# Expert blocks of layer 1 cut into pieces of 128 rows, and a block's rows sent for ahead of its weights

## The chip, the cores and the metric

The kernel runs on one core of a Trainium2 chip. A core has five engines with instruction streams of their own: TensorE (PE, matmuls into PSUM; its weight loads are listed as PEld), VectorE (DVE), ScalarE (ACT), GpSimd (POOL) and SyncE (SP, which here only issues DMAs). They synchronise by semaphores, and each works through its own list in order. The metric is device time in microseconds (us), lower is better.

## The reference

32 sequences of 256 tokens of width 128 pass two layers. Each layer adds an attention branch and a mixture of experts, both of the normalised input:

```python
# layer 0, per token row x (8 experts, top 2, F = 256)
topk_w, topk_idx = top_k(softmax(x @ gate_w), 2); topk_w /= sum(topk_w)
y = sum_k topk_w[k] * ((silu(x @ w_gate[e_k]) * (x @ w_up[e_k])) @ w_down[e_k])
# attention over the heads of one token, and a shared expert, are added to it

# layer 1 (14 experts, top 2, F = 256)
hh  = gelu(x @ w1[e] + b1[e])
out = hh @ w2[e] + b2[e]
moe = w0 * out[e_0] + w1 * out[e_1]
result = clip(x + moe, -100, 100)
# beside it a chain per sequence: conv, norm, q/k/v, two running means, norm, gelu MLP
```

Everything is float32. Each of the 8192 tokens goes to two experts of each layer, so a layer has 16384 (token, expert) rows.

## The kernel before, in words

The tokens are held as 16 chunks of 512. The experts work by sorted rows. For a group of chunks (a *route*) VectorE ranks the tokens by expert (`route`, `place`) and writes each token's two row numbers into `pos_u` and, for each block, its expert's number into `table`. GpSimd then scatters the token rows into a DRAM buffer `xs` (`scatter`, one indirect DMA for 128 rows, line 820), in which every expert's rows begin at a multiple of the block size. There are five routes: r0 and r1 (layer 0, eight chunks each), r2 (layer 1, chunks 0 to 7), r3 (chunks 8 to 12) and r4 (chunks 13 to 15).

A *block* is 256 rows (BT) of one expert. The program is static, so a route has as many blocks as any distribution could need: 39, 39, 45, 33 and 25. For a block:

- SyncE reads the expert's number from `table` (line 744) and sends for the weights into one of four slots of `w_ring` (layer 0: lines 749 and 751; layer 1: w1, w2, b1 and b2, lines 754 to 760), after the down projection of the block four before has freed the slot; then it sends for the rows, `xb` (line 766, three buffers), after the transposes of the block three before. Weights and rows of all blocks stand in one queue, in this order.
- TensorE transposes the rows (`x_block`, line 847, called bx in the order), multiplies by w1 (`gate_block`, line 923, bg), in layer 0 also by the up weights (line 931, bu), and by w2 (`down_block`, lines 948 for the bias b2 and 953, bd). ScalarE copies the transposed rows (line 1139), applies silu or gelu (lines 1144, 1148; in layer 1 one instruction for 128 of the 256 hidden features, with the bias b1), copies the result (1157) and sends it to `ys`.
- When all blocks of a route are stored, GpSimd gathers two result rows per token (`gather`, line 833) and VectorE adds them with their weights (`mix`).

Layer 0's attention (one chunk after the other, mostly VectorE) and layer 1's chains (pairs of chunks, TensorE, ScalarE and VectorE in turn) run beside the blocks. All engines but SyncE get their order from `plan()`: it simulates the stages with costs (us) and a due place `at` for each, and at each step takes, of the stages of an engine that are ready, the one with the lowest `at`. Blocks have due places spread evenly between the two numbers of `BLOCKS_AT`. SyncE and DMAs are not among its engines. In its order for TensorE before the change, all blocks of r3 stand ahead of the logits of r4, the last attention chunk's transposes stand after 26 of r3's 33 gates, and the ranks that release the scatter of r3 after 42 of r2's 45 gates.

GpSimd's order is written by hand: scatters r0 and r1, gathers of r0 (chunks 0 to 7), scatter r2, gathers of r1, scatter r3, gathers of r2, scatter r4, gathers of r3 and r4.

Of the kernel before, what the change touches and what calls it, by code (L numbers as in the profile page):

```python
# [15 lines left out]
P = 128  # L16
D = 128
# [27 lines left out]
BT = 2 * P  # L45


def block_count(layer, chunks):
    return (2 * CHUNK * len(chunks) + EXPERTS[layer] * (BT - 1)) // BT

# [11 lines left out]
BLOCKS = 64  # L62
assert max(SEG_BLOCKS) <= BLOCKS
# [45 lines left out]
def w_loads(block):  # L109

    return 2 if block < SEG_BASE[2] else 4
# [121 lines left out]
def plan():  # L233
# [222 lines left out]
def two_layers(nc, x, small, narrow, cols, wgu0, wd0, w1, w2, out):  # L456
# [8 lines left out]
    with ctx:  # L465
# [31 lines left out]
        starts = {n: sb("starts%d" % n, [P, E1, n]) for n in sorted({TILES * len(chunks) for _, chunks, _ in ROUTES})}  # L497
        ident = sm[:, S_ID:S_ID + D]
        inv_count = sm[:, S_COUNT:S_COUNT + SEQ]
        idle = sb("idle", [P, 160])  # L500
# [3 lines left out]
        table = sb("table", [1, ALL_BLOCKS], I32)  # L504
# [11 lines left out]
        w_ring = sb("w_ring", [P, W_RING, 3 * F])  # L516
        b1_ring = sb("b1_ring", [P, W_RING, HALVES])
        b2_ring = sb("b2_ring", [3, W_RING, D], BF16)
# [163 lines left out]

        def bias(at, n):
# [29 lines left out]
        def _(sp):  # L713
# [26 lines left out]
            for r, (layer, chunks, slab) in enumerate(ROUTES):  # L740
                sp.wait_ge(routed, r + 1)
                for j in range(SEG_BLOCKS[r]):
                    b = SEG_BASE[r] + j
                    e = sp.value_load(table[0:1, b:b + 1], min_val=0, max_val=EXPERTS[layer] - 1)
                    slot = b % W_RING
                    if b >= W_RING:
                        sp.wait_ge(dn_done, b - W_RING + 1)
                    if layer == 0:
                        sp.dma_start(w_ring[:, slot, 0:2 * F], wgu0[:, bass.ds(e, 1), :].squeeze(1))\
                            .then_inc(w_loaded[slot], 16)  # L750
                        sp.dma_start(w_ring[:, slot, 2 * F:3 * F].rearrange("p (f d) -> p f d", d=D),
                                     wd0[:, bass.ds(e, 1), :, :].squeeze(1)).then_inc(w_loaded[slot], 16)
                    else:
                        sp.dma_start(w_ring[:, slot, 0:F], w1[:, bass.ds(e, 1), :].squeeze(1))\
                            .then_inc(w_loaded[slot], 16)
                        sp.dma_start(w_ring[:, slot, 2 * F:3 * F].rearrange("p (f d) -> p f d", d=D),
                                     w2[:, bass.ds(e, 1), :, :].squeeze(1)).then_inc(w_loaded[slot], 16)
                        sp.dma_start(b1_ring[:, slot, :], b1_dram[:, bass.ds(e, 1), :].squeeze(1))\
                            .then_inc(w_loaded[slot], 16)
                        sp.dma_start(b2_ring[:, slot, :], b2_dram[:, bass.ds(e, 1), :].squeeze(1))\  # L760
                            .then_inc(w_loaded[slot], 16)
                    if j == 0:
                        sp.wait_ge(scattered[r], 2 * TILES * len(chunks) * 16)
                    if b >= XB_RING:
                        sp.wait_ge(xbT_filled, b - XB_RING + 1)
                    sp.dma_start(xb[:, b % XB_RING, :, :],
                                 xs[slab][j * BT:(j + 1) * BT, :].rearrange("(t p) d -> p t d", p=P))\
                        .then_inc(xb_loaded[b % XB_RING], 16)
# [10 lines left out]
        def _(pool):  # L779
# [26 lines left out]
            for mask in starts.values():  # L806
                nc.gpsimd.memset(mask[:, :, 1:], 1.0)
# [829 lines left out]
```

## Time and profile before

| | us |
|---|---|
| median of 3 runs | 1402.96 |
| lowest, highest run | 1401.47, 1404.55 |
| profiled execution, its own time | 1406.68 |
| profiled execution, span from first to last instruction | 1404.9 |
| mean granted TensorE clock | 0.89 of full speed |

Busy shares of the whole span are PE 79%, DVE 78%, ACT 48%, POOL 43%. Such shares are averages over stages with different limits: what binds in a stage is read from a view of that stage. In the views, "out<-in" names what an instruction writes and reads, L953 is line 953 of the kernel, and "A <- B" in a list of waits means that A stood idle until B was done. SPq is SyncE's queue. M, A and C are PSUM banks of the blocks, of attention and of the chains.

### The profile page before, as it was taken

The page shows a single profiled execution, that of the slowest core. Times are in us where ns is not written, and L with a number is a line of the kernel's source. Part 1 is how long each engine was busy: PE and PEld are TensorE (multiplying, and loading weights), DVE is VectorE, ACT ScalarE, POOL GpSimd, SP SyncE. Part 2 cuts the span into 40 slices and gives each one's busy share as a digit, 9 for nine tenths or more (in the row PEclk, how much of TensorE's full clock was granted, in tenths as well). Part 3 has the DMA queues.
Part 4 walks back from the last instruction along what each step waited for, and adds up shares of the span by engine and source line. Part 5 has one row for each costly group of instructions (what it writes and reads, how often), then busy time and mean ns, then how long its engine had stood idle before and what let it go on. Part 6 is the DMA issues. An engine that isn't in the chain of part 4 may idle for free.

```text
span 1404.9 us, 19062 instructions
## 1 busy us (share of the span) xinstructions
PE 1103.5 (79%) x5629; PEld 810.1 (58%) x5629; DVE 1099.7 (78%) x2116; ACT 673.0 (48%) x1424; POOL 610.1 (43%) x539
## 2 busy tenths in 40 slices
PE   4852689999988897777554989897578987899991
PEld 3542477776676774545431767576446666566760
DVE  6699599999889999998997789798888885553123
ACT  3350355445445644453333586766344744484550
POOL 4277788205363300000778874000787720772005
PEclk9965899999999999877686999998779998899996
DMA  9611476555474310000111645342226651153362
GB/s 327 278 46 47 121 232 188 164 173 165 146 223 134 110 50 8 1 0 0 47 44 55 173 134 148 102 122 84 68 81 190 170 157 42 63 140 106 107 184 64
DMA packets 203604, 164.85 MB, mean 117 GB/s; under 512 B 36430, under 2 KB 182222, under 8 KB 203374
## 3 DMA queue, kind: packets, MB, share of 16 engines
q1 hardware_dynamic: 137118, 104.33, 25.3%
q0 software_dynamic: 16384, 33.59, 8.1%
q10 hardware_dynamic: 50000, 25.73, 6.2%
q8 instruction: 46, 0.75, 0.2%
q14 instruction: 56, 0.46, 0.1%
HBM read 104.54 MB, written 59.01 MB: 116 GB/s over the span
## 4 chain that ended last, share of the span: by engine, by line
PE 46%; POOL 16%; DVE 10%; issue 8%; DMA 8%; ACT 7%; SPq 4%; POOLq 0%; ACTq 0%; DVEq 0%
POOL xs L820 14%; PE M L953 9%; PE M L923 7%; DMA xb<-xs 7%; PE M L931 3%; PE M L847 3%; PE A L982 2%; PE C L1080 2%; PE C L888 2%; PE C L847 2%; PE C L1059 2%; POOL rows L833 2%; PE A L1012 1%; DVE att_work L1446 1%; ACT xn_all L1113 1%
## 5 line engine op out<-in xcount | busy, mean ns | idle before, releaser
L820 POOL DMA_INDIRECT xs<-xn_all,pos_u x256 | 304.8, 1191 | 487.4 <-DVE pos_u L1389 410.6
L833 POOL DMA_INDIRECT rows<-ys,pos_u x256 | 290.3, 1134 | 284.4 <-DMA ys<-yb 161.3
L953 PE MATMUL M<-w_ring,act_b 128*128 128x128 f32 x1448 | 210.2, 290 | 8.6 <-ACT xbT L1139 8.6
L923 PE MATMUL M<-xbT,w_ring 128*128 128x256 f32 x724 | 197.5, 397 | 12.3 <-ACT xbT L1139 12.2
L953 PEld LDWEIGHTS M<-w_ring,act_b 128*128 128x128 f32 x1448 | 184.1, 196 | 38.1 <-issue 24.4
L923 PEld LDWEIGHTS M<-xbT,w_ring 128*128 128x128 f32 x724 | 133.4, 200 | 43.8 <-issue 16.3
L1442 DVE TENSOR_TENSOR att_work<-att_work 128x2048 f32<-128x2048 f32 x64 | 144.8, 2286 | 0.1
L1463 DVE TENSOR_TENSOR att_work<-att_work 128x2048 f32<-128x2048 f32 x64 | 144.9, 2283 | 0.0
L1446 DVE TENSOR_REDUCE att_work<-att_work 128x256 f32<-128x2048 f32 x64 | 144.1, 2277 | 0.0
L1472 DVE TENSOR_REDUCE att_work<-att_work 128x128 f32<-128x2048 f32 x64 | 142.6, 2250 | 0.0
L1157 ACT COPY yb<-M 128x256 f32<-128x256 f32 x181 | 67.3, 372 | 151.6 <-PE M L953 150.8
L847 PE MATMUL M<-sm,xb 128*128 128x128 f32 x362 | 76.4, 294 | 73.9 <-DMA xb<-xs 73.3
L1148 ACT ACTIVATE act_b<-M,b_ring 128x256 f32<-128x256 f32 x206 | 86.3, 470 | 66.1 <-PE M L923 66.0
L847 PEld LDWEIGHTS M<-sm,xb 128*128 128x128 f32 x362 | 46.2, 147 | 119.6 <-DMA xb<-xs 105.5
L847 PE MATMUL C<-sm,chain_work 128*128 128x128 f32 x192 | 37.5, 336 | 75.0 <-ACT chain_work L1215 39.1
L1139 ACT COPY xbT<-M 128x256 f32<-128x256 f32 x181 | 67.2, 371 | 59.6 <-PE M L847 58.9
L931 PE MATMUL M<-xbT,w_ring 128*128 128x256 f32 x312 | 82.9, 389 | 5.1 <-DVE act_b L1417 5.0
L847 PEld LDWEIGHTS C<-sm,chain_work 128*128 128x128 f32 x192 | 27.5, 172 | 83.3 <-ACT chain_work L1215 43.1
L1489 DVE SCALAR_TENSOR_TENSOR xn_all<-rows,w_pair,xn_all 128x128 f32<-128x128 f32 x128 | 36.5, 347 | 39.3 <-DMA rows<-ys,pos_u 38.7
L1417 DVE TENSOR_TENSOR act_b<-act_b,M 128x512 f32<-128x512 f32 x78 | 53.2, 682 | 16.8 <-PE M L931 15.5
L1144 ACT ACTIVATE act_b<-M 128x512 f32<-128x512 f32 x78 | 46.6, 597 | 37.7 <-PE M L923 37.0
L982 PE MATMUL A<-wqkv,att_work 128*128 128x384 f32 x128 | 59.1, 547 | 5.4 <-DVE att_work L1432 3.9
(259 smaller groups left out, 1995.4 us busy)
## 6 DMA issues: line engine op xcount, KB each, us to landing
w_ring<-w SPq DMA_DIRECT2D x206, 128.0 KB
xb<-xs SPq DMA_DIRECT2D x181, 128.0 KB
ys<-yb ACTq DMA_DIRECT2D x181, 128.0 KB
w_ring<-wgu SPq DMA_DIRECT2D x78, 256.0 KB
xs<-rows SPq DMA_DIRECT2D x20, 640.0 KB, 9.7
w_ring<-wd SPq DMA_DIRECT2D x78, 128.0 KB
x_all<-x SPq DMA_DIRECT2D x8, 512.0 KB, 12.0
xs<-xn_all,pos_u POOLq DMA_INDIRECT x256, 2.2
```

Source lines behind the costliest of these rows:

```text
L820: pool.indirect_dma_start(xs[group], bass.IndirectOffsetOnAxis(ap=pos_u[:, s, t:t + 1], axis=0), xn_all[:, t, :], None).then_inc(scattered ...
L833: pool.indirect_dma_start(rows[:, n % ROWS_RING, t, s, :], None, ys[r], bass.IndirectOffsetOnAxis(ap=pos_u[:, s, at:at + 1], axis=0))\
L847: last = nc.tensor.transpose(bank[:, t * P:(t + 1) * P], tile, ident)
L923: last = nc.tensor.matmul(M1[:, f * BT:(f + 1) * BT], w_ring[:, slot, f * P:(f + 1) * P], xbT[:, b % 2, :], start=True, stop=True)
L931: last = nc.tensor.matmul(M2[:, f * BT:(f + 1) * BT], w_ring[:, slot, F + f * P:F + (f + 1) * P], xbT[:, b % 2, :], start=True, stop=True)
L953: last = nc.tensor.matmul(bank[:, t * D:(t + 1) * D], act_b[:, b % 2, f, t * P:(t + 1) * P], w_ring[:, slot, 2 * F + f * D:2 * F + (f + 1) ...
L982: nc.tensor.matmul(bank[:, 0:QKV], xT[:, t * P:(t + 1) * P], wqkv[:, :], start=True, stop=False)
L1148: last = nc.scalar.activation(act_b[:, b % 2, f, :], M1[:, f * BT:(f + 1) * BT], ACT.Gelu, bias=b1_ring[:, b % W_RING, f:f + 1])
L1442: made[t % 2] = L.mark(v.tensor_tensor(prod[t % 2], q, k, ALU.mult))
L1446: summed[t % 2] = L.mark(v.reduce_sum(score[:, t, :, :], prod[t % 2], axis=AX.X))
L1463: made[t % 2] = L.mark(v.tensor_tensor(prod_v[t % 2], p, w, ALU.mult))
L1472: summed[t % 2] = L.mark(v.reduce_sum(att[:, t, :].rearrange("p (h d) -> p h d", d=DH), prod_v[t % 2], axis=AX.X))
```

## The change

Layer 1 gets pieces of 128 rows (`PIECE`), and every expert's rows are rounded up to a multiple of 128 instead of 256. A block is still 256 rows, but in layer 1 it is a pair of pieces (`PIECES`), each with an expert number and weights of its own; a weight slot grows by a third to hold two sets. With less rounding the static block counts of r2, r3 and r4 become 39, 27 and 19. TensorE's gate is one matmul per half of the hidden features and piece, 128 columns wide, the down projection takes each half of the rows with its piece's weights, and ScalarE's gelu is one instruction per half and piece. SyncE reads two numbers and sends two sets of weights and biases for a block of layer 1. In both layers the order of SyncE's queue changes: the weights of a route's first two blocks go ahead, then for each block its rows and after them its weights. The three masks `starts` become one buffer that GpSimd refills for the next route ahead of a scatter, with VectorE waiting for it; `BLOCKS` grows from 64 to 80.

```diff
+PIECE = (BT, P)
+PIECES = (1, 2)

 def block_count(layer, chunks):
-    return (2 * CHUNK * len(chunks) + EXPERTS[layer] * (BT - 1)) // BT
+    pieces = (2 * CHUNK * len(chunks) + EXPERTS[layer] * (PIECE[layer] - 1)) // PIECE[layer]
+    return -(-pieces // PIECES[layer])
...
-    return 2 if block < SEG_BASE[2] else 4
+    return 2 if block < SEG_BASE[2] else 4 * PIECES[1]
...
-                p.stage("ACT", "blocks", ("ba", b), 0.62 if layer == 0 else 0.85, at, ("PE", ("bg", b)),
+                p.stage("ACT", "blocks", ("ba", b), 0.62 if layer == 0 else 1.1, at, ("PE", ("bg", b)),
...
+        def weights(slot, layer, piece):
+            return w_ring[:, slot, piece * 2 * F:(piece * 2 + 3 - layer) * F]
...
+            def load_weights(r, j):
+                layer, b = ROUTES[r][0], SEG_BASE[r] + j
+                slot = b % W_RING
+                if b >= W_RING:
+                    sp.wait_ge(dn_done, b - W_RING + 1)
+                for s in range(PIECES[layer]):
+                    at = PIECE_BASE[r] + j * PIECES[layer] + s
+                    e = sp.value_load(table[0:1, at:at + 1], min_val=0, max_val=EXPERTS[layer] - 1)
+                    to = weights(slot, layer, s)
...
+                        sp.dma_start(to[:, 0:F], w1[:, bass.ds(e, 1), :].squeeze(1)).then_inc(w_loaded[slot], 16)
+                        sp.dma_start(to[:, F:2 * F].rearrange("p (f d) -> p f d", d=D),
+                                     w2[:, bass.ds(e, 1), :, :].squeeze(1)).then_inc(w_loaded[slot], 16)
+                        sp.dma_start(b1_ring[:, slot, s, :], b1_dram[:, bass.ds(e, 1), :].squeeze(1))\
                             .then_inc(w_loaded[slot], 16)
+                        sp.dma_start(b2_ring[:, slot, s, :], b2_dram[:, bass.ds(e, 1), :].squeeze(1))\
+                            .then_inc(w_loaded[slot], 16)
+
+            def load_rows(r, j):
+                b = SEG_BASE[r] + j
+                if j == 0:
+                    sp.wait_ge(scattered[r], 2 * TILES * len(ROUTES[r][1]) * 16)
+                if b >= XB_RING:
+                    sp.wait_ge(xbT_filled, b - XB_RING + 1)
+                sp.dma_start(xb[:, b % XB_RING, :, :],
+                             xs[ROUTES[r][2]][j * BT:(j + 1) * BT, :].rearrange("(t p) d -> p t d", p=P))\
+                    .then_inc(xb_loaded[b % XB_RING], 16)
+
+            for r in range(len(ROUTES)):
+                sp.wait_ge(routed, r + 1)
+                for j in range(2):
+                    load_weights(r, j)
+                for j in range(SEG_BLOCKS[r]):
+                    load_rows(r, j)
+                    if j >= 2:
+                        load_weights(r, j)
...
+            def mark_starts(r):
+                mask = starts_of(r)
+                nc.gpsimd.memset(mask[:, :, 1:], 1.0)
+                nc.gpsimd.memset(mask[:, :, 0:1], 0.0).then_inc(constants, 1)
...
             def scatter(r):
                 pool.wait_ge(placed, r + 1)
+                if r + 1 < len(ROUTES) and r >= 1:
+                    mark_starts(r + 1)
...
                 for f in range(HALVES):
-                    last = nc.tensor.matmul(M1[:, f * BT:(f + 1) * BT], w_ring[:, slot, f * P:(f + 1) * P],
-                                            xbT[:, b % 2, :], start=True, stop=True)
+                    for s in range(PIECES[layer]):
+                        last = nc.tensor.matmul(M1[:, f * BT + s * n:f * BT + (s + 1) * n],
+                                                weights(slot, layer, s)[:, f * P:(f + 1) * P],
+                                                xbT[:, b % 2, s * n:(s + 1) * n], start=True, stop=True)
...
                     for f in range(HALVES):
-                        last = nc.scalar.activation(act_b[:, b % 2, f, :], M1[:, f * BT:(f + 1) * BT], ACT.Gelu,
-                                                    bias=b1_ring[:, b % W_RING, f:f + 1])
+                        for s in range(2):
+                            last = nc.scalar.activation(act_b[:, b % 2, f, s * P:(s + 1) * P],
+                                                        M1[:, f * BT + s * P:f * BT + (s + 1) * P], ACT.Gelu,
+                                                        bias=b1_ring[:, b % W_RING, s, f:f + 1])
...
+                if r >= 2:
+                    dve.wait_ge(constants, r)
...
-                L.link(v.tensor_scalar(int_e[:, 0, 0:e], cum[:, :, n - 1], float(BT - 1), None, ALU.add))
+                L.link(v.tensor_scalar(int_e[:, 0, 0:e], cum[:, :, n - 1], float(PIECE[layer] - 1), None, ALU.add))
...
+                m = SEG_PIECES[r]
+                L.link(v.tensor_tensor(memory.past[0:1, 0:m, :],
+                                       sm[0:1, S_IOTA:S_IOTA + m].unsqueeze(2).to_broadcast([1, m, e]),
+                                       ends[0:1, :].unsqueeze(1).to_broadcast([1, m, e]), ALU.is_ge))
```

## Rows read from the trace of the kernel before

**Rows 1.** The page, chain that ended last: shares by engine, by line.

```profile
PE 46%; POOL 16%; DVE 10%; issue 8%; DMA 8%; ACT 7%; SPq 4%; POOLq 0%; ACTq 0%; DVEq 0%
POOL xs L820 14%; PE M L953 9%; PE M L923 7%; DMA xb<-xs 7%; PE M L931 3%; PE M L847 3%; PE A L982 2%; PE C L1080 2%; PE C L888 2%; PE C L847 2%; PE C L1059 2%; POOL rows L833 2%; PE A L1012 1%; DVE att_work L1446 1%; ACT xn_all L1113 1%
```

**Rows 2.** Windows: length; PE, PEld, DVE, ACT, POOL busy us (instructions); granted clock; DMA share, GB/s.

```profile
156.00:330.00 174.00, 160.94 (x896) 125.82 (x897) 160.62 (x134) 88.78 (x171) 83.51 (x66) 0.98 0.62 182
766.00:981.00 215.00, 192.34 (x1056) 142.13 (x1057) 174.25 (x346) 137.31 (x297) 75.83 (x66) 0.94 0.46 127
1041.00:1172.00 131.00, 115.08 (x622) 83.57 (x622) 100.68 (x223) 69.51 (x165) 73.59 (x64) 0.94 0.58 162
1226.00:1364.00 138.00, 131.50 (x663) 91.28 (x663) 45.78 (x172) 82.09 (x192) 38.32 (x40) 0.99 0.48 135
```

**Rows 3.** Waits of SyncE's queue, 770 to 975 us: total, times, longest.

```profile
SPq L754 <- PE M L953: 64.8, 22, 9.2
```

**Rows 4.** Waits of SyncE's queue, 1040 to 1165 us.

```profile
SPq L754 <- PE M L953: 14.3, 8, 4.3
```

**Rows 5.** Timeline of SyncE: first rows of segments r2 and r3, one block.

```profile
768.57 0.39 SPq L766 DMA_DIRECT2D xb<-xs  x1
...
1041.09 0.39 SPq L766 DMA_DIRECT2D xb<-xs  x1
...
1044.32 0.39 SPq L766 DMA_DIRECT2D xb<-xs  x1
1045.65 0.33 SPq L754 DMA_DIRECT2D w_ring<-w  x1
1046.09 0.38 SPq L756 DMA_DIRECT2D w_ring<-w  x1
1046.65 0.33 SPq L758 DMA_DIRECT2D b_ring<-b_dram  x1
1047.16 0.30 SPq L760 DMA_DIRECT2D b_ring<-b_dram  x1
1047.51 0.39 SPq L766 DMA_DIRECT2D xb<-xs  x1
```

**Rows 6.** SyncE's instructions of line 744: ns min/median/max.

```profile
L744 SPq TENSOR_LOAD <-table x181: 263/462/730, 61.7 to 1346.7; - x181
L744 SPq FUSED_REGOPS  x181: 152/152/181, 62.2 to 1347.2; - x181
```

**Rows 7.** Timeline of TensorE: ranks of r3, logits of r4.

```profile
974.62 0.28 PE L900 MATMUL C<-chain_work,before_h 128*128 128x280 bf16 x1
...
1166.86 0.60 PE L847 MATMUL A<-sm,xn_all 128*128 128x128 f32 x4
```

**Rows 8.** Groups by form, whole span: busy us, mean ns of one, idle before.

```profile
L953 PE MATMUL M<-w_ring,act_b 128*128 128x128 f32 x1448 | 210.2, 290 | 8.6 <-ACT xbT L1139 8.6
...
L923 PE MATMUL M<-xbT,w_ring 128*128 128x256 f32 x724 | 197.5, 397 | 12.3 <-ACT xbT L1139 12.2
...
L1148 ACT ACTIVATE act_b<-M,b_ring 128x256 f32<-128x256 f32 x206 | 86.3, 470 | 66.1 <-PE M L923 66.0
...
L847 PE MATMUL M<-sm,xb 128*128 128x128 f32 x362 | 76.4, 294 | 73.9 <-DMA xb<-xs 73.3 <-ACT yb L1157 0.4
...
L948 PE MATMUL M<-b_ring,ones_h 3*128 3x256 bf16 x103 | 29.1, 282 | 0.6 <-ACT yb L1157 0.6
```

**Rows 9.** The page, DMA issues: count and us from issue to landing.

```profile
xs<-xn_all,pos_u POOLq DMA_INDIRECT x256, 2.2
```

**Rows 10.** Waits by engine, 156 to 330 us: total, times, longest.

```profile
PE M L847 <- DMA xb<-xs: 20.1, 14, 13.8
```

**Rows 11.** Waits by engine, 330 to 645 us.

```profile
DVE act_b L1417 <- PE M L931: 12.5, 13, 2.4
...
PE M L847 <- DMA xb<-xs: 8.3, 14, 2.6
```

**Rows 12.** Waits by engine, 1230 to 1372 us.

```profile
POOL rows L833 <- DMA ys<-yb: 90.4, 1, 90.4
```

More of the change, by code:

```diff
@@ L61 @@
 BATCH = 4 * TILES
-BLOCKS = 64
-assert max(SEG_BLOCKS) <= BLOCKS
+BLOCKS = 80
+SEG_PIECES = [n * PIECES[route[0]] for n, route in zip(SEG_BLOCKS, ROUTES)]
+PIECE_BASE = [sum(SEG_PIECES[:i]) for i in range(len(ROUTES))]
+assert max(SEG_PIECES) <= BLOCKS
 SLOTS = BLOCKS * P
@@ L496, in two_layers @@
         tri_b = sb("tri_b", [P, P])
-        starts = {n: sb("starts%d" % n, [P, E1, n]) for n in sorted({TILES * len(chunks) for _, chunks, _ in ROUTES})}
+        starts = sb("starts", [P, E1 * GROUP_TILES])
+        ones_e = sb("ones_e", [P, E1])
         ident = sm[:, S_ID:S_ID + D]
         inv_count = sm[:, S_COUNT:S_COUNT + SEQ]
-        idle = sb("idle", [P, 160])
+        idle = sb("idle", [P, 112])
         w_pair = sb("w_pair", [P, 2, ALL_TILES])
         pos_u = sb("pos_u", [P, 2, ALL_TILES], U32)
-        table = sb("table", [1, ALL_BLOCKS], I32)
+        table = sb("table", [1, sum(SEG_PIECES)], I32)
         stats = sb("stats", [P, BATCH, 6])
@@ L738, in _ @@
             sp.wait_ge(b_stored, 64)
[L740 to L747, printed above, removed]
+            def load_weights(r, j):
[7 more added lines that the diff above has]
+                    to = weights(slot, layer, s)
@@ L748, in _ @@
                     if layer == 0:
-                        sp.dma_start(w_ring[:, slot, 0:2 * F], wgu0[:, bass.ds(e, 1), :].squeeze(1))\
-                            .then_inc(w_loaded[slot], 16)
-                        sp.dma_start(w_ring[:, slot, 2 * F:3 * F].rearrange("p (f d) -> p f d", d=D),
+                        sp.dma_start(to[:, 0:2 * F], wgu0[:, bass.ds(e, 1), :].squeeze(1)).then_inc(w_loaded[slot], 16)
+                        sp.dma_start(to[:, 2 * F:3 * F].rearrange("p (f d) -> p f d", d=D),
@@ L805, in _ @@
             nc.gpsimd.memset(ones_h[:, :], 1.0)
-            for mask in starts.values():
-                nc.gpsimd.memset(mask[:, :, 1:], 1.0)
-                last = nc.gpsimd.memset(mask[:, :, 0:1], 0.0)
-            last.then_inc(constants, 1)
+            nc.gpsimd.memset(ones_e[:, :], 1.0)
+            mark_starts(0)
             prep()
@@ L948, in down_block @@
                     nc.tensor.matmul(bank[:, 0:2 * D], ones_h[0:3, :],
-                                     b2_ring[:, slot, :].unsqueeze(1).to_broadcast([3, 2, D]),
-                                     start=True, stop=False)
+                                     b2_ring[:, slot, :, :], start=True, stop=False)
                 for t in range(2):
+                    down = weights(slot, layer, t * P // PIECE[layer])[:, (2 - layer) * F:(3 - layer) * F]
                     for f in range(HALVES):
                         last = nc.tensor.matmul(bank[:, t * D:(t + 1) * D], act_b[:, b % 2, f, t * P:(t + 1) * P],
-                                                w_ring[:, slot, 2 * F + f * D:2 * F + (f + 1) * D],
+                                                down[:, f * D:(f + 1) * D],
                                                 start=(layer == 0 and f == 0),
@@ L1380, in place @@
                 L.link(v.scalar_tensor_tensor(cum, few[:, F_M1, 0:e].unsqueeze(2).to_broadcast([P, e, n]),
-                                              float(BT), cum, ALU.mult, ALU.add))
+                                              float(PIECE[layer]), cum, ALU.mult, ALU.add))
                 L.link(v.tensor_tensor(logit, rank_bank[:, 0:n * e].rearrange("p (t e) -> p t e", e=e),
```

39 lines of the change are left out of this document (14 added, 25 removed).

## Prediction

> **What bounds the kernel now.** I read the chain of waits first, for who holds the end [rows 1]: TensorE's work is 46% of the span, the scatters' 14% stand ahead of every expert segment, and 7% is waiting for a block's rows (xb). That is an average over stages, so the second view is the table of stretches [rows 2]. I call the five expert segments r0 to r4 (ROUTES): r0 and r1 are layer 0, r2 to r4 are layer 1, which the change rebuilds. In r0 TensorE and VectorE are both 92% busy (161 of 174 us). In r2 TensorE is at 192 of 215, in r4, the tail, at 131.5 of 138: there TensorE is the bound. In r3 it has 115 of 131 and VectorE 101, so something else sets the pace.
>
> The third view, SyncE's own waits, says what. SyncE sends for each block's weights and rows, in order. In r2 it stood 64.8 us waiting for a weight slot that a down projection frees [rows 3]; in r3 only 14.3 us of 125 [rows 4]. A queue that hardly waits is itself the bound. Its timeline [rows 5] gives the price of a block: from one xb to the next 3.19 us (1044.32 to 1047.51), with xb, the read of the expert's number and the address 1.33 us until the first weight DMA, then steps of 0.44, 0.56, 0.51 and 0.35. Of the 1.33, xb takes 0.39 and the table read 0.46 + 0.15 [rows 6]. 33 blocks at 3.19 are 105 us; r3 took 125.8 from its first xb (1041.09) to the logits that follow its last gate (1166.86) [rows 5, 7].
>
> **The change, part by part.**
>
> *Fewer blocks.* block_count gives 39, 27 and 19 for r2, r3, r4 where it gave 45, 33, 25: 18 fewer of 103. TensorE's busy time for a block today, each group's busy time over its count [rows 8]: two transposes 2 x 0.211, four gate instructions 4 x 0.273, the bias 0.282, eight down 8 x 0.145, together 2.96 us. Afterwards the gate is eight of 128 columns. Their price from below is the same columns in the same time, 1.09 us, from above the 256-column duration for each, 2.18; the nearest row is the down projection's, the same shape, so 8 x 0.145 = 1.16, and a block is 3.03. In the tail that is 25 x 2.96 = 74.0 against 19 x 3.03 = 57.6: 16.4 us less TensorE work.
>
> The row for 128 columns is 0.145 us against 0.273 for 256, nearly half. The Trainium skill, page "TensorE: Matmul & The Clock Gate", section "Back-to-back issue gap", speaks against narrowing: 81 ns at 128 columns, 131 ns at 512, since weight loads set a floor. Interpolated to 98 ns at 256, an estimate from that page, the gate would grow by 8 x 81 / (4 x 98) = 1.65 instead of 1.06, the tail would give 12 us less, and the sum below would end near 1442 us. The row of this kernel's own instruction decides.
>
> *Twice the weights.* SyncE now reads two experts and sends eight weight and bias DMAs for a block, and one xb. The second piece costs what the first does without xb: 0.35 + (1.33 - 0.39) + 0.44 + 0.56 + 0.51 = 2.80, so a block is 3.19 + 2.80 = 6.0 us. The lower bound is bare DMA instructions, 4 x 0.33 more, 4.5; the upper twice the whole, 6.4. I take 6.0, because the instructions are the same ones. The loads of a block must all land before its gate; I take 2.2 us for landing, that of a scatter, the nearest one printed [rows 9], so a gate can start 5.7 + 2.2 = 7.9 us after its block's xb goes out. The first two blocks' weights are there early. With T the moment the scatter is done, block k of a segment (from 0) can start its gate at T + 0.8 + 6.0 (k - 2) + 7.9.
>
> Bytes don't bind: r3 moves 27 x 768 KB of blocks instead of 33 x 512 KB, 3.9 MB more than the 162 GB/s x 131 us = 21.2 MB it moved at a share of 0.58 [rows 2], in a longer stretch.
>
> *r3.* The last gate, k = 26, can start at T + 152.7 and takes about 2; the logits follow at T + 154.7, against T + 125.8 today: **+29 us**. r4's routing, its scatter and the chains of pairs 5 and 6 stand behind those logits on TensorE, so all move. At SyncE's lower bound, 4.5, the gate would be ready at T + 0.8 + 108 + 6.4 = T + 115 and nothing would be lost.
>
> *r2.* Today the ranks that release scatter(3) run at 974.62 [rows 7], behind 42 of 45 gates; T is 768.6 [rows 5]. The same share of 39 is 36.4 gates, so the last is number 35.4, ready at T + 0.8 + 200.4 + 7.9 = 977.7, the ranks 2 later: +5. That would hold if SyncE never stood still. But rings of three and four blocks let it run ahead only a little; TensorE's order mixes runs of five to ten blocks with attention and chain work, in a run SyncE sets the pace, and outside it TensorE needs its old time. If the order puts all 39 ahead, the last is ready at 993.3 and the ranks come at 996: +21. I take **+12**, as the order is unknown between these.
>
> *Rows ahead of weights.* Today xb of block b goes out behind weights that wait for down(b-4); afterwards behind those of b-1, one block earlier, about 3 us. In r0, TensorE waited 20.1 us for rows, of which 13.8 is one wait for the scatter, which stays [rows 10]; in r1 and after 8.3 [rows 11]. So at most 6.3 + 8.3 = 14.6 us go. VectorE is as busy there, and what reaches it from blocks is 12.5 us of waits for an up projection [rows 11]. Between 0 and -14.6, I take **-4**: VectorE's order, nearly full, sets when layer 1 can start.
>
> *Tail, r4.* From the 16.4 us I take **-10**: SyncE's last gate there is ready at T + 0.8 + 96 + 7.9 = 104.7, earlier than TensorE gets to it, so SyncE holds back runs only; but chain 7 must go through its own steps, and the end hangs on the last block's ys, for which GpSimd waits 90.4 us today [rows 12]. Bounds: 0 and -16.4.
>
> *Costed at nothing.* ScalarE's gelu goes from two of 0.470 us to four [rows 8], between 0.94 and 1.88 a block; ScalarE is busy 70 of 131 us in r3, and SyncE's 6.0 covers it; in the tail it has 56 us idle for at most 18 more. VectorE's table for r2 has 78 x 14 entries instead of 64 x 14 and comes after pos_u, so the scatter doesn't wait. GpSimd fills the start masks of the next route ahead of scatters, two memsets on an engine that then works for 50 us; uncovered, under 2 us each. VectorE's new wait for them stands in place(r) ahead of attention work, but the masks are filled during scatter(r-1), a whole segment before. Three clears fewer leave the head, where the first scatter waits for routing.
>
> **Sum.** -4 + 12 + 29 - 10 = +27 us. The profiled execution's span is 1404.9 and its own time 1406.68, 3.7 over the median of 1402.96; the terms are differences, so I add them to the median: 1430.
>
> **Rivals.**
>
> *Issue time is hidden after all: faster.* If the second piece costs SyncE under about 1.7 us, a block is under 4.9, and 24 x 4.9 + 0.8 + 7.9 = 126.3 no longer makes r3 late. Then TensorE's savings count: 16 us in r3 (33 x 2.96 = 97.7 against 27 x 3.03 = 81.8), 15 in r2, of which VectorE leaves perhaps half, 8 each, with 10 in the tail and 4 in layer 0: -30, **1373**. For it: SyncE stood 64.8 us idle in r2. Against: in r3 it did not, and 3.19 us a block is plain in its timeline. The Trainium skill, page "DMA: Bandwidth & Descriptors", section "Issuing engines are not separate DMA queues", calls the sequencer's time to start a DMA "usually small relative to the DMA itself"; by that rule this rival is what happens. This trace disagrees: SyncE's 3.19 us a block are more than the 2.2 in which a transfer lands. 0.13.
>
> *The order makes it worse.* plan() orders TensorE's work by costs in which SyncE does not figure. By them a run of blocks takes 2.6 a block (gate 0.9, hand-over 0.25, gelu 0.85, copy 0.4, hand-over 0.2), afterwards, with the gelu at 1.1, 2.85, so that some 25 of 27 fit where 27 of 33 stood ahead of the last attention chunk. If that chunk's transposes land behind all of r3's blocks, its sum, norm and logits come some 21 us after the last gate: +51 instead of +29, with +21 in r2: -4 + 21 + 51 - 10 = +58, **1461**. 0.12.
>
> *It evens out.* r2's lateness disappears in waits for VectorE, r3 loses 13 instead of 29, layer 0 and the tail give 4 and 10: **1402**. For it: VectorE has 40 us idle in r2. 0.10, half of it within 0.2% (2.8 us, about what this measurement can tell from no change), the rest mostly slower.
>
> **Numbers.** My forecast has 0.65. Faster: 0.13 + 0.02 = 0.15; within 0.2%: 0.05; slower: 0.65 + 0.12 + 0.03 = 0.80. Terms at their low ends, with r3 at 5.6 us a block (0.8 + 24 x 5.6 + 7.5 + 2 - 125.8 = 19), give -14.6 + 5 + 19 - 16.4 = -7, or 1396; at their high ends, with 6.4 a block (+39), 0 + 21 + 39 + 0 = +60, or 1463, just past the order's price. So 1397 to 1463, which leaves out the first rival and what little lies above. The forecast alone: 1412 to 1450.
>
> **What would show it.** Right: xb to xb near 6.0 us in r2 and r3, with SyncE hardly waiting for down projections; TensorE idle ahead of the gate for w_ring, where today it idles for xb; r3 from its first xb to the logits near 155 us; scatter(3) starting some 8 us later than now; gate instructions of 128 columns near 0.145 us of busy time; the tail shorter by about 10. Wrong: xb to xb near 4.5, or SyncE still waiting tens of microseconds in r3; then the blocks are TensorE's again and the kernel is faster. Wrong the other way: TensorE standing for long at the last chunk's attention behind r3.

## The result, and the profile after

The changed kernel takes 1465.94 us (median of 4 runs, 1460.8 to 1468.56) against 1403.65 for the kernel before beside it (4 runs): a ratio of 1.0435, 95% interval 1.0408 to 1.0462. It is slower by 62 us; I had forecast 27 and a range up to 1463. The profiled spans are 1466.7 and 1404.9, so the traces hold 61.8 us of it.

The chain that ended last, from the page of the changed kernel (compare [rows 1]):

```profile
PE 41%; POOL 15%; DVE 13%; issue 13%; SPq 10%; ACT 6%; DMA 2%; POOLq 0%; ACTq 0%; DVEq 0%
```

SyncE's queue (SPq) has gone from 4% to 10%, "issue" from 8% to 13%, and DMA, mostly the wait for a block's rows, from 8% to 2%. The wait for data has become a wait for the instructions that send for it. SyncE's waits in r2 (755 to 983 us), then in r3 (1067 to 1225 us), answer [rows 3, 4] (line, releaser: total us, times, longest; the wait for the scatter ahead of each is left out):

```profile
SPq L763 <- PE M L991: 2.0, 2, 1.5
...
SPq L763 <- PE M L991: 0.7, 2, 0.4
```

The waits for a down projection to free a weight slot fell from 64.8 and 14.3 us to 2.0 and 0.7: inside a segment SyncE now hardly rests. One block of SyncE in the timeline of r3 (start, duration), against [rows 5]:

```profile
1079.93 0.39 SPq L785 DMA_DIRECT2D xb<-xs  x1
1081.27 0.34 SPq L770 DMA_DIRECT2D w_ring<-w  x1
1081.71 0.39 SPq L771 DMA_DIRECT2D w_ring<-w  x1
1082.29 0.33 SPq L773 DMA_DIRECT2D b_ring<-b_dram  x1
1082.80 0.30 SPq L775 DMA_DIRECT2D b_ring<-b_dram  x1
1084.09 0.34 SPq L770 DMA_DIRECT2D w_ring<-w  x1
1084.53 0.38 SPq L771 DMA_DIRECT2D w_ring<-w  x1
1085.09 0.33 SPq L773 DMA_DIRECT2D b_ring<-b_dram  x1
1085.60 0.30 SPq L775 DMA_DIRECT2D b_ring<-b_dram  x1
1085.95 0.39 SPq L785 DMA_DIRECT2D xb<-xs  x1
```

From xb to xb 6.02 us, as forecast (6.0); but the mean over 35 blocks of r2 (xb 3 at 762.45, xb 38 at 982.85) is 6.30 and over 23 of r3 6.23, because now and then one instruction is issued late. On TensorE the same thing shows as idle time ahead of the narrow gate, 67.2 us in all (groups by form, columns of [rows 8]):

```profile
L960 PE MATMUL M<-xbT,w_ring 128*128 128x128 f32 x680 | 115.5, 324 | 76.8 <-issue 67.2 <-ACT xbT L1177 9.4
```

The profile names no semaphore there, only "issue". That it is the weights is inferred: the last gate of r2 starts at 990.27, 1.6 us after the last send of its weights (988.64). In the timeline (start, duration, the idle time before in brackets):

```profile
990.27 2.05 PE L960 MATMUL M<-xbT,w_ring 128*128 128x128 f32 x8 [3.38 <-issue]
...
997.37 0.44 PE L934 MATMUL C<-chain_work,before_h 128*128 128x280 bf16 x1
...
1088.17 2.05 PE L960 MATMUL M<-xbT,w_ring 128*128 128x128 f32 x8 [3.76 <-issue]
...
1230.11 0.60 PE L881 MATMUL A<-sm,xn_all 128*128 128x128 f32 x4
```

The second and the fourth row are the ranks of r3 and the logits of r4, the milestones of [rows 7]; the first is the last of r2's 39 gates. With SyncE's first rows of r2 and r3 the 61.8 us split up:

| stretch | before | after | change | forecast |
|---|---|---|---|---|
| start to the first xb of r2 | 768.57 | 754.99 | -13.6 | -4 |
| from there to the ranks of r3 | 206.05 | 242.38 | +36.3 | +12 |
| ranks to the first xb of r3 | 66.47 | 69.53 | +3.1 | 0 |
| from there to the logits of r4 | 125.77 | 163.21 | +37.4 | +29 |
| logits of r4 to the end | 238.04 | 236.59 | -1.4 | -10 |

The first xb of r2 and of r3 in the changed kernel, three at once since the rows go ahead:

```profile
754.99 1.61 SPq L785 DMA_DIRECT2D xb<-xs  x3
...
1066.90 1.41 SPq L785 DMA_DIRECT2D xb<-xs  x3
```

And the same stretches as windows, with the columns of [rows 2]; here they are r2, r3 and r4:

```profile
755.00:997.00 242.00, 200.01 (x1145) 153.22 (x1146) 167.09 (x327) 139.60 (x355) 70.20 (x63) 0.89 0.51 140
1067.00:1230.00 163.00, 125.59 (x614) 99.31 (x615) 93.37 (x207) 64.45 (x188) 65.15 (x64) 0.74 0.55 150
1290.00:1425.00 135.00, 122.32 (x646) 88.06 (x644) 46.23 (x174) 76.69 (x204) 37.66 (x39) 0.94 0.52 142
```

In r3 TensorE is busy 77% of the stretch where it was 88%, and its granted clock fell from 0.94 to 0.74.

### The profile page after: what moved, and what is told of

Its sections match the earlier page's. It is cut to its first block, busy times and chain, and to the rows that moved or that the text cites. A ratio compares the mean times of both kernels' runs of the same rounds, so it can differ in the third digit from the quotient of the medians.

```text
span 1466.7 us, 20134 instructions
## 1 busy us (share of the span) xinstructions
PE 1116.4 (76%) x5699; PEld 835.1 (57%) x5699; DVE 1096.9 (75%) x2116; ACT 667.5 (46%) x1522; POOL 602.0 (41%) x542
## 2 busy tenths in 40 slices
DMA packets 222734, 176.34 MB, mean 120 GB/s; under 512 B 48000, under 2 KB 201600, under 8 KB 222496
## 3 DMA queue, kind: packets, MB, share of 16 engines
HBM read 119.87 MB, written 55.08 MB: 119 GB/s over the span
## 4 chain that ended last, share of the span: by engine, by line
PE 41%; POOL 15%; DVE 13%; issue 13%; SPq 10%; ACT 6%; DMA 2%; POOLq 0%; ACTq 0%; DVEq 0%
POOL xs L854 14%; PE M L991 9%; PE M L960 8%; PE M L969 3%; SPq L763 3%; SPq L771 2%; PE M L881 2%; SPq L773 2%; SPq L770 2%; PE A L1020 2%; DVE att_work L1489 1%; PE C L881 1%; PE C L922 1%; POOL rows L867 1%; SPq L775 1%
## 5 line engine op out<-in xcount | busy, mean ns | idle before, releaser
L867 POOL DMA_INDIRECT rows<-ys,pos_u x256 | 278.7, 1089 | 286.8 <-DMA ys<-yb 152.8
L854 POOL DMA_INDIRECT xs<-xn_all,pos_u x256 | 308.1, 1203 | 204.3 <-DVE pos_u L1431 127.3
L960 PE MATMUL M<-xbT,w_ring 128*128 128x128 f32 (+1 forms) x992 | 199.1, 345 | 76.8 <-issue 67.2
L960 PEld LDWEIGHTS M<-xbT,w_ring 128*128 128x128 f32 x992 | 158.9, 219 | 108.5 <-issue 87.6
L1187 ACT ACTIVATE act_b<-M,b_ring 128x128 f32<-128x128 f32 x340 | 96.8, 368 | 153.2 <-PE M L960 153.1
L1197 ACT COPY yb<-M 128x256 f32<-128x256 f32 x163 | 60.8, 373 | 134.1 <-PE M L991 128.6
L881 PE MATMUL M<-sm,xb 128*128 128x128 f32 x326 | 70.6, 302 | 47.3 <-DMA xb<-xs 45.0
L969 PE MATMUL M<-xbT,w_ring 128*128 128x256 f32 x312 | 81.6, 384 | 6.6 <-DVE act_b L1460 6.2
L1177 ACT COPY xbT<-M 128x256 f32<-128x256 f32 x163 | 61.7, 378 | 47.7 <-PE M L881 47.7
L1532 DVE SCALAR_TENSOR_TENSOR xn_all<-rows,w_pair,xn_all 128x128 f32<-128x128 f32 x128 | 36.4, 346 | 37.5 <-DMA rows<-ys,pos_u 36.9
```

The lines of the kernel that those rows point to most:

```text
L854: pool.indirect_dma_start(xs[group], bass.IndirectOffsetOnAxis(ap=pos_u[:, s, t:t + 1], axis=0), xn_all[:, t, :], None).then_inc(scattered ...
L867: pool.indirect_dma_start(rows[:, n % ROWS_RING, t, s, :], None, ys[r], bass.IndirectOffsetOnAxis(ap=pos_u[:, s, at:at + 1], axis=0))\
L881: last = nc.tensor.transpose(bank[:, t * P:(t + 1) * P], tile, ident)
L960: last = nc.tensor.matmul(M1[:, f * BT + s * n:f * BT + (s + 1) * n], weights(slot, layer, s)[:, f * P:(f + 1) * P], xbT[:, b % 2, s * n:( ...
L969: last = nc.tensor.matmul(M2[:, f * BT:(f + 1) * BT], w_ring[:, slot, F + f * P:F + (f + 1) * P], xbT[:, b % 2, :], start=True, stop=True)
L1187: last = nc.scalar.activation(act_b[:, b % 2, f, s * P:(s + 1) * P], M1[:, f * BT + s * P:f * BT + (s + 1) * P], ACT.Gelu, bias=b1_ring[:, ...
```

## The experiments

My first theory: SyncE's issue time, 6.0 us and more a block, holds the gates, and the loss is that and no more. Its rivals: the bytes, the narrower gates and gelus, the written order of TensorE's work. Each run's ratio is to the kernel before, run beside it.

**One part alone: the rows ahead (e1).** The kernel before, with only SyncE's loop changed; load_weights sends one set of 256 rows, as before:

```diff
...
+                for j in range(2):
+                    load_weights(r, j)
                 for j in range(SEG_BLOCKS[r]):
...
+                    load_rows(r, j)
+                    if j >= 2:
+                        load_weights(r, j)
```

> The kernel before with the new order on SyncE's queue alone: a block's rows ahead of its weights, the first two blocks' weights ahead of all; blocks of 256 rows, one weight set each. Theory (the earlier start of r2 by 13.6 us in the changed kernel belongs to this part, and SyncE's block keeps its 3.19 us): the first xb of r2 near 755 and the rest as before, so about 1390 us. Rival (the earlier start comes with the pieces, for instance from their smaller blocks of layer 1 in the plan): within 3 us of before, 1400 to 1407 us.

1385.98 us, ratio 0.9865 (0.9825 to 0.9905). The first xb of r2 goes out at 754.60, 14.0 us earlier, as in the changed kernel; from the first xb of r3 to the logits of r4 another 7 us go. This part of the change is a gain, and the pieces' loss is some 80 us, not 62. How far one trace can be trusted here: e4 and e6 below have the layer 0 and the written order of the kernel before, and their first xb of r2 goes out at 772.30 and 761.88, where it had 768.57. So a figure for layer 0 out of one pair of traces is good to some 5 us.

**The other part alone: the pieces (e2).** The changed kernel with that edit taken back:

```diff
-                for j in range(2):
-                    load_weights(r, j)
                 for j in range(SEG_BLOCKS[r]):
+                    load_weights(r, j)
                     load_rows(r, j)
-                    if j >= 2:
-                        load_weights(r, j)
```

> The changed kernel with SyncE's queue in the order of before: a block's weights ahead of its rows. The pairs of pieces stay. Theory (SyncE's issue time is the pace in r2 and r3, the rows ahead only help layer 0): about 13 us over the changed kernel, 1479 us. Rival (sending rows ahead delays the weights and is itself part of the loss): below the changed kernel, 1440 to 1460 us.

1527.84 us, ratio 1.0851 (1.0800 to 1.0903). It is slower than the changed kernel as expected, by 62 us where I had said 13. The first xb of r2 is at 780.11 (25 later than in the changed kernel), and r2, r3 and the tail are longer by 14, 14 and 9 us. TensorE's wait for rows, from 755 us on, is 124.6 us in 51 waits here and 29.9 in 6 in the changed kernel: each block's rows now stand behind both its weight sets.

**Fewer issues, the same bytes (e3).** w1, w2 and b1 of an expert are laid side by side in one array on the host, so that a piece is sent by two DMAs where there were four:

```diff
-                        sp.dma_start(to[:, 0:F], w1[:, bass.ds(e, 1), :].squeeze(1)).then_inc(w_loaded[slot], 16)
-                        sp.dma_start(to[:, F:2 * F].rearrange("p (f d) -> p f d", d=D),
-                                     w2[:, bass.ds(e, 1), :, :].squeeze(1)).then_inc(w_loaded[slot], 16)
-                        sp.dma_start(b1_ring[:, slot, s, :], b1_dram[:, bass.ds(e, 1), :].squeeze(1))\
-                            .then_inc(w_loaded[slot], 16)
+                        sp.dma_start(w_ring[:, slot, s * SET:(s + 1) * SET], w12[:, bass.ds(e, 1), :].squeeze(1))\
+                            .then_inc(w_loaded[slot], 16)
...
```

> The changed kernel with w1, w2 and b1 of an expert laid side by side in one array, so that a piece's set is sent by two DMAs where there were four; bytes, pieces, gates, gelus and the planned order stay. SyncE's block then holds one table read and DMA pair less three issues per piece, by the medians of its steps about 6.0 less 4 x 0.5 = 4.0 to 4.3 us. Theory (SyncE's issue time is the pace of the gates in r2 and r3): the gates of r2 end by some 36 x 1.9 = 68 us earlier as far as SyncE goes, TensorE's own 3.03 us per block plus fillers then sets them, and the time falls by 40 to 70 us, to 1395 to 1425 us. Rivals: the written order alone makes the loss (ranks and logits behind all gates whatever SyncE does), then it stays above 1445 us; the doubled bytes make it, then it stays near 1465 us.

1371.19 us, ratio 0.975 (0.9711 to 0.9789): 95 us below the changed kernel, 25 more than I had allowed, with the same order, gates and 119.87 MB read. By the milestones r2 gives 41, r3 40 and the tail, which I had left out, 13. SyncE's block in its timeline:

```profile
1034.65 0.40 SPq L782 DMA_DIRECT2D xb<-xs  x1
1036.03 0.34 SPq L770 DMA_DIRECT2D w_ring<-w  x1
1036.55 0.30 SPq L772 DMA_DIRECT2D b_ring<-b_dram  x1
1037.84 0.34 SPq L770 DMA_DIRECT2D w_ring<-w  x1
1038.36 0.30 SPq L772 DMA_DIRECT2D b_ring<-b_dram  x1
1038.70 0.39 SPq L782 DMA_DIRECT2D xb<-xs  x1
```

4.05 us a block. In r2 SyncE waits for weight slots again, so it is no longer the bound there:

```profile
SPq L763 <- PE M L988: 41.2, 12, 8.2
```

Its r3, as a window:

```profile
1029.00:1152.00 123.00, 98.73 (x614) 77.70 (x614) 91.23 (x196) 64.96 (x189) 73.11 (x64) 0.94 0.72 200
```

So the bytes aren't it: they pass at 200 GB/s here, at 150 in the changed kernel. And 123 us for r3 in place of 163, with TensorE's clock back at 0.94, came of four instructions fewer a block. The merge also cuts the number of DMA packets, from 222,734 to 173,767 on the pages; but e7 below moves all 222,734 in 1378 us, so their number doesn't make the loss either.

**More issues alone (e4).** The kernel before with a second table read and four tiny DMAs per layer 1 block, whose target nobody reads:

```diff
+                        again = sp.value_load(table[0:1, b:b + 1], min_val=0, max_val=EXPERTS[layer] - 1)
+                        for i in range(4):
+                            sp.dma_start(spare[:, b, i, :], b1_dram[:, bass.ds(again, 1), :].squeeze(1))\
+                                .then_inc(spare_sent, 16)
...
```

> The kernel before with a second table read and four more tiny DMAs in every block of layer 1, which bring a copy of b1 to an unused place: SyncE's block takes about 6.2 us in place of 3.19, and the weights, the compute, and the planned order stay as before. Theory (SyncE's issue time alone suffices for the loss): r2 later by up to 36 x 3 less its 64.8 us of SyncE's waiting, so some 35 to 45 us, r3 by 35 to 60 us, in all 1465 to 1510 us. Rival (the bytes, the narrower gates or the order make the loss): within 10 us of before.

1646.62 us, ratio 1.1716 (1.1670 to 1.1762): slower by 241 us with none of the change's bytes, gates or order (each copy is 1 KB). One block:

```profile
1006.00 0.58 SPq L772 DMA_DIRECT2D xb<-xs  x1
1007.38 0.34 SPq L756 DMA_DIRECT2D w_ring<-w  x1
1007.82 0.38 SPq L758 DMA_DIRECT2D w_ring<-w  x1
1008.38 0.33 SPq L760 DMA_DIRECT2D b_ring<-b_dram  x1
1008.89 0.31 SPq L762 DMA_DIRECT2D b_ring<-b_dram  x1
1010.17 2.43 SPq L766 DMA_DIRECT2D spare<-b_dram  x4
1012.66 0.58 SPq L772 DMA_DIRECT2D xb<-xs  x1
```

6.66 us. I had the direction and far too small a size: I let the plan's slack swallow a part again. A plain account, made with the results known, does better: blocks times added issue time, less what SyncE used to wait. With 6.66 - 3.19 = 3.47 added, r2 gives 45 x 3.47 - 64.8 = 91 us, r3 33 x 3.47 - 14.3 = 100 and the tail, where SyncE used to wait 44.7 us for slots, 25 x 3.47 - 44.7 = 42; by the milestones r2 is longer by 87, r3 by 97.5 and the tail by 51. For the changed kernel the same account has 39 x 6.30 - 45 x 3.19 - 64.8 = 37 for r2 and 27 x 6.23 - 33 x 3.19 - 14.3 = 49 for r3. Measured are 36 and 37 against the kernel before, and 40 and 44 against e1, which has the rows ahead too. The account is thus good to some 10 us, and r2's near fit is in part luck.

**The narrower compute alone (e6).** The kernel before with gates and gelus cut at 128 rows, both by the same weights:

```diff
+                n = (BT, P)[ROUTES[segment_of(b)][0]]
                 for f in range(HALVES):
-                    last = nc.tensor.matmul(M1[:, f * BT:(f + 1) * BT], w_ring[:, slot, f * P:(f + 1) * P],
-                                            xbT[:, b % 2, :], start=True, stop=True)
+                    for s in range(BT // n):
+                        last = nc.tensor.matmul(M1[:, f * BT + s * n:f * BT + (s + 1) * n],
+                                                w_ring[:, slot, f * P:(f + 1) * P],
+                                                xbT[:, b % 2, s * n:(s + 1) * n], start=True, stop=True)
...
```

> The kernel before with its layer 1 gates and gelus cut into pieces of 128 rows, both pieces by the same weights: four gate matmuls and four gelus a block where there were two; SyncE's work, bytes and blocks stay. Theory (the narrower compute was worth little in the changed kernel): by the forecast's 0.07 us more TensorE time a block over 103 blocks at most +7 us, so 1401 to 1412 us. Rival (the narrower gates and the second pair of gelus are a good part of the loss of 62 us): 1420 us or more.

1411.44 us, ratio 1.0056 (1.0034 to 1.0079): about 8 us, at the upper end of the theory's range. The gate's two shapes stand side by side in its groups by form, 128 columns in layer 1 and 256 in layer 0 (busy us, mean ns of one | idle before):

```profile
L925 PE MATMUL M<-xbT,w_ring 128*128 128x128 f32 x824 | 117.6, 288 | 14.2 <-ACT xbT L1142 14.2
L925 PE MATMUL M<-xbT,w_ring 128*128 128x256 f32 x312 | 83.1, 390 | 0.0
```

117.6 / 824 = 0.143 us and 83.1 / 312 = 0.266: cutting costs 7% of the gate's time. I had priced the narrow one at 0.145. In the changed kernel itself the narrow gate takes 115.5 / 680 = 0.170 us (its row stands above); TensorE's granted clock is lower there, 0.74 in r3 where it was 0.94.

**The same instructions in another order (e7).** On the host, the planner that writes the engines' orders gets SyncE as a fifth engine:

```diff
...
+            b = first + j
+            if j < n:
+                p.stage("SP", "loads", ("rows", b), 0.4, b, ("POOL", ("scatter", r)), ("PE", ("bx", b - XB_RING)))
+                p.stage("SP", "loads", ("weights", b), (1.7, 5.8)[layer], b, ("PE", ("bd", b - W_RING)))
...
                 p.stage("PE", "blocks", ("bg", b), 0.9, at, ("ACT", ("bx", b)), ("ACT", ("ba", b - 1)),
+                        ("SP", ("weights", b)),
...
```

> The changed kernel with one addition on the host: the planner that writes the engines' orders counts SyncE as an engine, with 0.4 us for a block's rows and 5.8 us for a layer 1 block's weights. The kernel's instructions are the same, their order isn't: the ranks of r3 stand behind 30 gates of r2 in place of 39, the last logits ahead of r4 behind 17 gates of r3 in place of 27. Theory (the loss is SyncE's pace times the gates that the written order puts ahead of the next routing): ranks some 9 x 6.3 = 57 us earlier, and the gates left over run during the 69.5 us from ranks to rows; likewise some 50 us in r3; SyncE's own end binds then, 755 + 85 x 6.2 + 59 = 1341 us at least, so 1360 to 1410 us. Rival (SyncE's pace costs the same in any order): within 15 us of the changed kernel, 1450 to 1480 us.

1378.81 us, ratio 0.9822 (0.9799 to 0.9846): 87 us below the changed kernel, though SyncE's steps take what they took there. The rival, and with it my first theory that SyncE's pace is the whole loss, fell. Where the time went shows in SyncE's waits between the segments, from its last block of r2 to the first xb of r3; the changed kernel's first, in a fence of its own, then e7's:

```profile
SPq L785 <- DMA xs<-xn_all,pos_u: 49.4, 1, 49.4
SPq L763 <- DVE table L1439: 16.9, 1, 16.9
```

```profile
SPq L790 <- DMA xs<-xn_all,pos_u: 3.2, 1, 3.2
```

In the changed kernel the ranks of r3 stand behind all 39 gates of r2. From its last send of r2 (988.64) to the first xb of r3 (1066.90) SyncE has nothing of r2 left to send and rests for 66.3 of 78 us, although it sets the pace inside the segments; between r3 and r4 it rests 55.1 us (36.3 + 18.8) in the same way. The rest itself is not new. The kernel before has 59.9 us of it between r2 and r3:

```profile
SPq L766 <- DMA xs<-xn_all,pos_u: 55.0, 1, 55.0
SPq L744 <- DVE table L1396: 4.9, 1, 4.9
```

Between r3 and r4 it has 60.9 (33.7 + 27.2), and e3 has 68.6 and 66.0. What is new is that SyncE, with 6.2 us a block, lacks this time.

In e7 the ranks stand behind 30 gates and run at 953.31, 201.7 us after the first xb of r2 (242.4 in the changed kernel); SyncE sends the remaining blocks while the routing and the scatter run, the last xb of r2 at 998.97, and the logits of r4 come 107.1 us after the first xb of r3 in place of 163.2. Part of this work has moved behind those logits: the tail is longer by 13.7 us (250.3 in place of 236.6).

**Both repairs (e8), and both without the pieces (e9 to e11).** e8 is e3 with SyncE in the plan, at 0.4 and 3.8 us a block:

> The run with w1, w2 and b1 in one DMA (1371 us), its planner counting SyncE with 0.4 and 3.8 us a layer 1 block. Ranks of r3 stand behind 38 gates in place of 39, the last logits ahead of r4 behind 25 in place of 27. If the order costs as much as SyncE's pace times the gates moved: 1 x 4 + 2 x 4 = 12 us less at most, 1358 to 1371 us. Rival (SyncE's pace no longer sets the gates at 4.0 us a block): 1371 us, within 5.

1355.44 us, ratio 0.9652 (0.9627 to 0.9676). This is the fastest. It took 16 us off e3, 4 more than I had allowed at most (14 by the ratios, whose intervals reach 3 and 5 us to either side).

e9 is e1 (blocks of 256 rows, one set each) with one DMA for w1, w2 and b1; e10 adds SyncE to its plan; e11 is e1 with SyncE in the plan and no merged DMA. Their edits are those above, with 1.7 and 2.8 us for a layer 1 block's weights.

> The kernel before with the rows sent ahead (1386 us) and w1, w2 and b1 of a block in one DMA: SyncE's block of layer 1 falls from 3.19 to about 2.1 us, pieces stay at 256 rows. Theory (SyncE at 3.19 us is about TensorE's pace, and it waits for down projections in r2): 1380 to 1388 us. Rival (SyncE's issue is a part of the bound even at one set a block): 1360 to 1378 us, no slower than the pairs of pieces with the same merge, 1371 us; then the pieces themselves bring nothing.

> Blocks of 256 rows with one set each, rows sent ahead, w1, w2 and b1 in one DMA (1374 us), and the planner counting SyncE with 0.4 and 1.7 us a block: the counterpart of the best pairs of pieces (1355 us) without the pieces. The written order hardly changes: the last logits ahead of r4 stand behind 32 gates in place of 33. Theory (at one set a block SyncE is no bound, so counting it changes nothing; what pairs of pieces then save is the fewer blocks): 1370 to 1378 us. Rival (the planner's knowledge of SyncE helps any kernel, and the pieces bring nothing): 1350 to 1362 us.

> The kernel before with rows sent ahead (1386 us), four DMAs a set, the planner counting SyncE with 0.4 and 2.8 us a layer 1 block: the counterpart of the changed kernel in the other order (1379 us) without the pieces. The last logits ahead of r4 stand behind 31 gates in place of 33. Theory (the order matters only where SyncE's block is far longer than TensorE's): 1380 to 1388 us, so no faster than the pairs of pieces in their better order. Rival: 1360 to 1375 us, and the pieces cost time in any order.

e9: 1374.06, ratio 0.9795 (0.9770 to 0.9819), in the rival's range: even at 3.19 us a block the issues were a part of the bound. Against e1 the traces give 6.8 us in r3, 6.2 in the tail and nothing in r2. e10: 1367.65, ratio 0.9719 (0.9662 to 0.9776): 2 us below my theory's range and above the rival's, with an interval that overlaps e9's, so what the planner gains there isn't settled. e11: 1366.37, ratio 0.9721 (0.9665 to 0.9776): my theory missed, the planner's knowledge of SyncE is worth 20 us at 256 rows too, though the ranks of r3 stay behind 42 gates. All eight kernels with rows sent ahead, as ratios to before:

| ratio to before | old order | SyncE in the plan |
|---|---|---|
| 256 rows, four DMAs a set | 0.9865 (e1) | 0.9721 (e11) |
| pairs of pieces, four DMAs a set | 1.0435 (the change) | 0.9822 (e7) |
| 256 rows, two DMAs a set | 0.9795 (e9) | 0.9719 (e10) |
| pairs of pieces, two DMAs a set | 0.9750 (e3) | 0.9652 (e8) |

The pieces cost 5.7% with both faults, 1.0% with the order mended, and nothing once the issues are cheap: there they are ahead by 0.5 and 0.7%, with intervals that still overlap (e8's ends at 0.9676, e10's begins at 0.9662), so that this small gain isn't settled by the times. With SyncE in the plan the merge, too, brings blocks of 256 rows nothing (0.9721 and 0.9719).

**What the rows ahead are worth in the mended order (e12).** e7 with a block's weights ahead of its rows:

> The changed kernel in the other order (1379 us), with a block's weights sent ahead of its rows as before the change, and the planner told of that. The same change cost 62 us in the changed kernel's own order. Theory (with weights first every row block stands behind 5.8 us of weights and TensorE's transposes wait with it, in layer 0 some 20 us in all and in each of r2 to r4 one or two blocks of 6.2 us): 1415 to 1445 us. Rival (the 62 us were the order's, and only layer 0's share is left): 1395 to 1410 us.

1415.31 us, ratio 1.0065 (1.0038 to 1.0092): 36 us over e7, where the same edit cost 62 in the order of the change. Of the 28.8 us between the spans (e12's profiled execution, 1408.65, is its shortest) 18.3 are layer 0's (first xb of r2 at 769.88 against 751.60). The time lies at the low end of the theory's range, but not by its reasons: r2 is longer by 3.6 us, r3 by 4.9 and the tail not at all, where I had one or two blocks of 6.2 each. In both orders layer 0 has a large share (25 us there, 18 here); of what the rows ahead are worth in layer 1, 37 us in the order of the change, some 10 are left in this one.

## Why the prediction was right in direction and wrong in size

By the traces the sum is 34.8 us too low: r2 is 24.3 us over its term, the tail 8.6, r3 8.4, and the stretch from ranks to rows, taken as unchanged, 3.1, while layer 0 gave 9.6 more than I took. The step that failed is r2's: how many gates stand ahead of the ranks.

**The bound, and SyncE's block: right.** The 6.0 us of eight sends and two table reads, added up from the steps of one block, is what an undisturbed block takes (6.02). The late single issues that make the mean 6.2 to 6.3 were in no term; what delays them stays open.

**The rival "Issue time is hidden": false, but its condition and its price were good.** I had written that under 4.9 us a block the kernel would come to 1373. e3 sends a block in 4.05 us and takes 1371. Its terms fit less well than their sum: against the kernel before e3 has -10 in layer 0, -5 in r2, -3 in r3 and -14 in the tail, where I had -4, -8, -8 and -10. The Trainium skill, page "DMA: Bandwidth & Descriptors", section "Issuing engines are not separate DMA queues", calls the issue time "usually small relative to the DMA itself". For one send this trace agrees: it steps by 0.44 to 0.56 us, and a row block lands in 2.9 by the page of the changed kernel. My objection, that SyncE's 3.19 us are more than a transfer's 2.2, set five sends and a read against a single transfer. What the sentence leaves open is what many sends cost: those of a block stand one behind the other, 6.02 us of them, and e4 lost 241 us to issues whose DMAs carry almost nothing.

**r2, +12: mis-sized, it measured +36.** I took "the same share of 39", 36.4 gates, as what stands ahead of the ranks, and a mean with the case that all do. All 39 do, and two down projections behind them: the last gate is at 990.27, 235.3 us after the first xb, and the ranks 7.1 later where I had 2 (4.2 in e3, where the last gate and each of the two down projections take little over half the time). The ranks thus ran 23 us later than before, not 8. Of the last gate's 235.3, my formula gives 224.7 for number 38 at 6.0 us, and 36 x 0.3 = 11 us are the mean period. The upper bound of +21 was therefore too low as well. How many gates stand ahead could have been read from the plan's order, which is written before the kernel runs, without any time.

**r3, +29: mis-sized, it measured +37.** The formula's last gate at T + 152.7 is at T + 157.5 (mean period 6.23), and the logits follow 5.75 us later where I had 2. 4.8 + 3.75 = 8.5 is the difference.

**Layer 0, -4: mis-sized, it measured -13.6.** e1 alone gives -14.0, so it is the rows ahead. I let VectorE, nearly full, absorb most of it; yet most of the bound of 14.6 came through: the first xb of r2 is at 755.9 on average in the changed kernel, e1, e3 and e9, and at 767.6 in the kernel before, e4 and e6, 12 us apart. In r0 the changed kernel's TensorE waits for rows once, 15.2 us for the scatter, in place of the 14 waits of [rows 10].

**The tail, -10: wrong, it measured -1.4.** I said SyncE's last gate would be ready at 104.7 us, earlier than TensorE gets to it; it came at 125.0 (1414.82), because SyncE, having stood for a weight slot for 11.6 us in the middle, had ten blocks at about 6.1 us left to send. With cheap issues the term comes out: in e3 the tail, from its logits at 1152.33 to its end at 1376.0, is 223.7 us, 14.4 less than before.

**The rival "The order makes it worse", 1461: close in time, not in mechanism.** The logits came 5.75 us after r3's last gate, not 21. But that the plan knows nothing of SyncE was the right suspicion: e7 shows that in a better order the same instructions take 1379 us. The cause of the loss is thus a product. SyncE needs 6.2 us a block, and the written order lets it rest 66 and 55 us between segments because routing waits for the last gate. Neither alone makes it: the kernel before and e3 rest about as long and are 62 and 95 us faster, and e7 sends the same blocks and is 87 us faster. Either repair takes 87 to 95 us off the changed kernel.

**The narrow gate: right.** 0.143 us against 0.145 forecast, in e6, whose mean granted clock is that of the kernel before (0.90 and 0.89); in the changed kernel, at 0.85, it is 0.170. Two of 128 cost 2 x 0.143 / 0.266 = 1.07 of one of 256. The estimate from the Trainium skill's page "TensorE: Matmul & The Clock Gate", section "Back-to-back issue gap", 1.65, isn't what this kernel's rows show.

**Open:** why the plan with SyncE in it gains 20 us at 256 rows and four DMAs (layer 0 gives 7, r2 4, r3 5, the tail 5 by the milestones), and so how much of e7's 87 us is this and not SyncE's rest.

## What to carry to other kernels

Add up what a queue must issue per block, instruction by instruction, and set it against the block's compute before splitting work into smaller pieces: here the loss was, to some 10 us a segment, blocks times added issue time less what the queue used to wait, and merging sends by data layout won it back. An order made by a planner that leaves the issuing queue out can let that queue rest between stages though it is the bound inside them; put it in as an engine. Count from the written order, not by shares, what stands ahead of the instruction that starts the next stage.

## What the runs showed of the hardware

TensorE's granted clock was lower where it paused more. In r3 the changed kernel and e3 run 614 matmul instructions each; at a granted 0.74 they are busy 125.6 us, at 0.94 98.7. A gate of eight in r3 takes 2.05 us behind a pause of 3 to 4 us, 256 ns each, where e6's mean over its whole span, 0.143 us a piece, makes 1.14: the stretch runs on a mixture of the 1.2 and 2.4 GHz levels. Here a queue that was late also slowed the engine that waited for it.

A small DMA cost its queue as much here as a large one. In e4 four copies of 1 KB take 2.43 us together, no less than four steps of 0.44 to 0.56 between the other sends; and e3's send of 257 KB takes 0.34 us of SyncE, the same as one of 128 KB.
